# Sixteen stack rows placed at every eighth partition instead of at 16 neighbours

### What does this kernel compute?

```python
x = x + self_attn(layernorm(x))             # causal, with a linear bias per head
x = x + cross_attn(layernorm(x), ctx_1024)  # queries from x, keys and values from the context
x = x + tanh(layernorm(x) @ W @ A1 @ A2 + bias)

# inside the self attention
scores = einsum('bhqd,bhkd->bhqk', q, k) / sqrt(16) + alibi_bias_causal
out = einsum('bhqk,bhkd->bhqd', softmax(scores), v)
# the cross attention is the same without bias and mask
```

### Which lines change?

The three copies of a set go to rows 0, 8, ..., 120, to rows 4, 12, ..., 124 and to rows 1, 9, ..., 121. The two bias rows move from 32 and 33 to 2 and 3, the shift row from 96 to 127. So a score matmul contracts over 128 rows instead of 97, and a maximum matmul over 127 instead of 96; the rows between hold zeros. At the start the bias rows are first built in rows 0 and 1 of `k_stack[0]` and copied from there into both stacks, and SyncE waits for all these row settings before its first load.

```diff
-TRIPLE = (0, 16, 64)
+TRIPLE = (0, 4, 1)
+ROWSTEP = 8
 VW = HD + 1
-AUG = 32
-SHIFT = 96
+AUG = 2
+SHIFT = 127
...
-            sp.dma_start(k_stack[1][AUG:AUG + 2, :, :].bitcast(F32), k_stack[0][AUG:AUG + 2, :, :].bitcast(F32))\
-                .then_inc(sem("rows_set"), 16)
+            for p in range(2):
+                sp.dma_start(k_stack[p][AUG:AUG + 2, :, :].bitcast(F32), k_stack[0][0:2, :, :].bitcast(F32))\
+                    .then_inc(sem("rows_set"), 16)
+            sp.wait_ge(sem("rows_set"), 16 * 7)
...
                 for row, half_ in zip(TRIPLE, (0, 1, 0)):
-                    sp.dma_start(xk_stack[row:row + HD, b % 2, :, :].rearrange("r h t -> r (h t)").bitcast(F32),
+                    sp.dma_start(xk_stack[row:P:ROWSTEP, b % 2, :, :].rearrange("r h t -> r (h t)").bitcast(F32),
                                  scr_xk[half_, b % 2]).then_inc(sem("xk_stacked"), 16)
...
                     for row, half_ in zip(TRIPLE, halves):
-                        sp.dma_start(stacks[b % 2][row:row + HD, :, :].rearrange("r h t -> r (h t)").bitcast(F32),
+                        sp.dma_start(stacks[b % 2][row:P:ROWSTEP, :, :].rearrange("r h t -> r (h t)").bitcast(F32),
                                      nat[:, half_, :, :].rearrange("p a t -> p (a t)"))\
                             .then_inc(sem(f"{name}_stacked"), 16)
...
-                        pe.wait_ge(sem("rows_set"), 16 * 6)
+                        pe.wait_ge(sem("rows_set"), 16 * 7)
...
-                last = dve.tensor_copy(k_stack[0][AUG:AUG + 2, 4 * n:4 * n + 4, :].rearrange("p h t -> p (h t)"),
+                last = dve.tensor_copy(k_stack[0][0:2, 4 * n:4 * n + 4, :].rearrange("p h t -> p (h t)"),
```

### Where does the old version spend its time?

One profiled execution on the slowest core, in us unless ns is written; L12 is line 12 of the kernel. 1 busy time (PEld: TensorE's weight loads), 2 busy tenths in 40 slices (PEclk: granted clock), 3 DMA queues, 4 the chain that ended last, 5 costly groups with the idle time before them and its releaser, 6 DMA issues.

```text
span 2790.1 us, 70718 instructions
## 1 busy us (share of the span) xinstructions
PE 2495.2 (89%) x23737; PEld 2048.2 (73%) x23864; DVE 1714.9 (61%) x3714; ACT 1403.3 (50%) x3067; POOL 714.5 (26%) x1359
## 2 busy tenths in 40 slices
PE   3789999999999999999999999999999999999985
PEld 2577777777777777777777777777777777777774
DVE  3365666665666666666666566666666666656652
ACT  2245555555555545555555555555455555455542
POOL 2112222222222222222222222222222222222221
PEclk8799999999999999999999999999999999999996
DMA  3466556566556556556656655655665665665541
GB/s 74 63 89 90 88 88 96 84 90 93 82 85 96 91 83 96 84 87 96 90 83 93 92 87 87 96 89 85 96 88 81 93 95 85 92 87 87 90 76 21
DMA packets 162889, 240.65 MB, mean 86 GB/s; under 512 B 21790, under 2 KB 86030, under 8 KB 159766
## 3 DMA queue, kind: packets, MB, share of 16 engines
q1 hardware_dynamic: 161304, 239.99, 57.2%
q10 hardware_dynamic: 1536, 0.01, 0.0%
HBM read 53.12 MB, written 33.55 MB: 31 GB/s over the span
## 4 chain that ended last, share of the span: by engine, by line
PE 57%; DMA 24%; DVE 6%; SPq 4%; issue 4%; ACT 4%; ACTq 1%; POOL 0%; DVEq 0%; POOLq 0%
DMA q_stack<-q_nat 12%; PE ps_misc L474 10%; DMA ctx_in<-in_ctx 9%; PE ps_misc L488 9%; PE ps_max L540 4%; SPq L394 4%; PE ps_score L585 3%; PE ps_score L572 3%; PE ps_max L553 3%; PE ps_attend L600 3%; PE ps_max L530 3%; PE ps_score L574 3%; PE ps_score L576 3%; PE ps_misc L630 2%; PE ps_max L536 2%
## 5 line engine op out<-in xcount | busy, mean ns | idle before, releaser
L901 DVE TENSOR_REDUCE neg_max_s<-ps_max 128x2 f32<-128x512 f32 (+1 forms) x768 | 483.1, 682 | 111.3 <-PE ps_max L530 73.0
L750 ACT ACTIVATE probs<-ps_score 128x384 f32<-128x384 f32 x1024 | 470.0, 492 | 141.3 <-PE ps_score L576 135.4
L757 ACT ACTIVATE xprobs<-ps_score 120x512 f32<-120x512 f32 x512 | 295.5, 599 | 244.4 <-PE ps_score L585 237.1
L1018 POOL TENSOR_SCALAR ve_LN<-mv_LN 128x2 f32<-128x2 f32 x192 | 36.8, 191 | 1342.7 <-DVE mv_LN L923 1342.7
L574 PE MATMUL ps_score<-q_stack,k_stack 97*128 97x256 f32 x1024 | 378.1, 369 | 0.0
L909 DVE TENSOR_REDUCE neg_max_x<-ps_max 128x4 f32<-128x480 f32 x512 | 314.2, 651 | 70.3 <-PE ps_max L553 70.3
L572 PE MATMUL ps_score<-mask_k,ident_b 128*128 128x256 bf16 x1024 | 290.9, 284 | 22.6 <-DMA q_stack<-neg_max_t_s 15.0
L576 PE MATMUL ps_score<-q_stack,k_stack 97*128 97x256 f32 x1024 | 291.1, 284 | 0.0
L1044 POOL TENSOR_TENSOR res<-res,chain_n 128x512 f32<-128x512 f32 x64 | 82.4, 1288 | 605.2 <-ACT chain_n L795 605.2
L585 PE MATMUL ps_score<-xq_stack,xk_stack 97*120 97x256 f32 x1024 | 227.2, 314 | 3.5 <-DMA xq_stack<-neg_max_t_x 2.8
L574 PEld LDWEIGHTS ps_score<-q_stack,k_stack 97*128 97x128 f32 x1024 | 206.6, 202 | 1.5
(11 more groups left out here) (153 smaller groups left out, 6026.9 us busy)
## 6 DMA issues: line engine op xcount, KB each, us to landing
k_stack<-k_nat SPq DMA_DIRECT2D x192, 256.0 KB, 6.9
q_stack<-q_nat SPq DMA_DIRECT2D x192, 256.0 KB, 7.2
xq_stack<-q_nat SPq DMA_DIRECT2D x192, 256.0 KB, 6.0
xk_stack<-scr_xk SPq DMA_DIRECT2D x192, 128.0 KB, 3.7
x_in<-in_x SPq DMA_DIRECT2D x64, 256.0 KB, 3.2
scr_xk<-k_nat SPq DMA_DIRECT2D x32, 512.0 KB, 6.8
out_y<-res SPq DMA_DIRECT2D x64, 256.0 KB, 2.2
ctx_in<-in_ctx SPq DMA_DIRECT2D x32, 240.0 KB, 7.9
```

Of the source, the lines that this page charges most:

```text
L750: act.activation(probs[:, h % 8, :], bank_of("SCORE", i, b, h)[:, P:4 * P], ACT.Exp)\
L757: act.activation(xprobs[0:C, at:at + 2, :], blocks(bank_of("XSCORE", i, b, u))[0:C], ACT.Exp).then_inc(sem("xprobs_ready"), 1)
L901: dve.tensor_reduce(o, ins, AX.X, ALU.max, negate=True).then_inc(sem("max_taken"), 1)
```

### What were the times without the change?

| | before |
|---|---|
| median of 3 runs | 2786.0 us (2784.29 to 2793.15) |
| profiled execution | 2791.88 us, span 2790.1 us |
| TensorE matmul busy | 2495.2 us (89%) |
| VectorE, ScalarE, GpSimd busy | 61%, 50%, 26% |
| SyncE's DMA queue | 239.99 MB, 57.2% of 16 engines |
| granted TensorE clock, mean | 0.954 |
| chain that ended last | PE 57%, DMA 24% (q_stack<-q_nat 12%, ctx_in<-in_ctx 9%) |

### What was predicted before the run?

TensorE was taken to set the pace, its matmuls filling 89% of the span. Waits of 164 us plus 29 us of slow matmuls gave at most 193 us; with about a fifth returning, 155 us remained: 2630 us, between 2560 and 2715.

### Did it help?

The edit saved 8.1% of the run time.

| | before | after |
|---|---|---|
| median of 4 runs | 2785.14 us | 2561.35 us (2558.81 to 2563.2) |
| ratio, 95% interval | | 0.919 (0.9171 to 0.921) |
| span of the profiled execution | 2790.1 us | 2560.4 us |
| TensorE matmul busy | 2495.2 us (89%) | 2422.5 us (95%) |
| granted TensorE clock, mean | 0.954 | 0.985 |

The kernel is 8.1% faster. The same view as the earlier trace rows, now of the kernel after: the DMA view from 1400 to 1490 us, with the rate in 40 slices and the median us to landing.

A forecast was written before the change was run, and what follows sets the result against it.

The forecast's parts named there:

- Both waits vanish, 164 us: TensorE's waits for the context load (90.3 us) and the stacked queries (74.1 us) both disappear, saving 164 us.
- the forecast's 6.5 and 3.1 us for a set: Transfer time of three copies into a stack: 6.5 us at 118 GB/s before, about 3.1 us at up to 250.
- Low clock, 29 us: Twelve query projection matmuls run slowly after each context wait; 0.9 us times 31, or 29 us, go with the wait.
- A fifth to come back as other waits: About a fifth of the 193 us upper bound returns as TensorE waits for ScalarE, VectorE and small transfers, leaving 155 us.
- Copies one and three share destinations, 2880 us: Shared destinations slow every set by 1.5 us, both waits grow, 63 times 1.5 us, to 2880 us; chance of slower 0.04.
- A rate that belongs to each row, 2786 us: Each row has its own rate however rows lie, so time stays at 2786 us; chance of within 0.3% is 0.08.

### Why the forecast had the cause right and the size too small

**Cause: right, and shown.** The gain of 224 us comes from the copies into the stacks. Onto 16 neighbouring rows they ran at 109 to 120 GB/s and landed after 6 to 7 us; onto every eighth row they land after 3.6 us. TensorE's waits for the context load (queued behind them) and for the stacked queries fell from 164.4 to 4.9 us, and with these stops went stretches at half clock: matmul busy time fell by 72.7 us. Sum 232 us, span difference 229.7 us. The rows are the cause and nothing else in the change: at every second row, with the old 97 contraction rows, the kernel took 2575.0 us (0.9224 of before, interval 0.9198 to 0.9251), and with all the rest of the change kept but every copy split in two and put onto rows 16 apart it took 2887.2 us.

**Where the 69 us went.** The forecast was 2630 us: 2786, less 164 for the two waits, less 29 for matmuls at a low clock, plus a fifth of that gain, 38 us, come back as other waits. Measured were 2561.35 us, at the very bottom of the range of 2560 to 2715. Two terms failed, both in the same direction: the low clock, and the fifth that was to come back.

**Both waits vanish, 164 us: right.** The measured fall was 159.5 us. The step behind it, that a set of three copies takes 3.4 us less, holds as well: the context load behind such a set landed after 4.2 us instead of 7.9. (With KB of 1024 bytes, as the profile counts them, the forecast's 6.5 and 3.1 us for a set are 6.7 and 3.1.)

**Low clock, 29 us: too small, by 44 us.** This is the mis-sized term. The forecast priced twelve matmuls of the query projection at one context wait (2.41 against 1.48 us, 0.9 us times 31). For that projection the price was nearly right: all matmuls of its line were busy 402.7 us before and 368.8 after, 33.9 us less, or 1.1 us per wait. What it left out is the rest. The four transposes ahead of the projection took 13.8 us less, and at least 25 us went elsewhere, among it behind waits for the queries: after 9 of the 32 the clock of the next 3 us was 0.50 to 0.59. How these 25 us divide was not measured.

**A fifth to come back as other waits: wrong.** Forecast 38 us, measured about nothing. All other waits of TensorE in the trace add up to 105.4 us before (269.8 less 164.4) and 106.5 us after (111.4 less 4.9). The wait for the small transfer of the maxima grew by 4.0 us, that for the exponentials shrank by 2.4. VectorE and ScalarE, at 67% and 55% busy after, still kept up. The forecast gave no row for this term. Without it and with the clock's 72.7 us the forecast's own sum gives 2786 - 164 - 73 = 2549 us, 12 us under the measured time. Of these, 5 are the wait for the queries that is left, and 6 that the waits were read from a profiled execution of 2791.9 us but taken off a median of 2786.

**Copies one and three share destinations, 2880 us: did not occur.** They do so in the changed kernel, and copies there land after 3.6 us; with all three copies within 63 rows they landed after 3.8 to 3.9 us.

**A rate that belongs to each row, 2786 us: refuted.** The number of rows stayed 16 per copy, and a copy landed after 3.6 us instead of 6 to 7.

**Spread and distance are not the same.** With each copy split in two, rows 16 apart over the whole array took 2887.2 us at 110 to 114 GB/s, and rows four apart 2621.5 us at 156 to 167 GB/s, one run each. The Trainium skill, "SBUF — State Buffer", section "Door 1: The DMA port swizzle", counts ports by bits 2 to 4 and bit 6 of the row: four for the slow pattern and for 16 neighbours, eight for every fourth, second or eighth row. All five patterns that were timed fall to the slow or the fast side as it has them: 2887 us and 2786 us with four ports, 2621, 2575 and 2561 us with eight.

**The two halves of the change do not add up.** Spread alone, the self attention's copies gave 0.949 of the time (-143 us) and the cross attention's 1.025 (+69 us): together -74 us, while the whole change gave -224 us. With only the cross attention's copies spread, the context comes early and the keys' copies are still slow. ScalarE then waited 159.6 us to overwrite the keys' buffer (24.5 before, 43.3 with the whole change), and TensorE 114.7 us for the exponentials behind that (7.1 before, 4.7 with the whole change), with half clock after it. In the kernel before, the late context had hidden that wait. This is the traces' account; no run removed that wait alone.

### What carries over to other kernels?

Where a copy between on-chip buffers runs at a flat rate well under what other stretches of the same queue reach, look at which partitions it lands on: a copy onto 16 rows at every second or eighth partition landed after 3.6 to 3.9 us where 16 neighbours took 6 to 7, for a change of constants. Rows 16 apart brought nothing. When waits fall away, ask of every stretch behind them what ran there at a low clock, and not only of the group right behind one wait; and do not add the busy times of groups that overlap, as they count the same time twice. Try the whole set of copies before judging one: here one half alone made the kernel slower.

### What was not expected of the hardware?

- Behind each of the 31 context waits before the change (1.8 to 3.2 us) the granted clock of the next 3 us was 0.50 to 0.64. With only the self attention's copies spread, TensorE waited 31 times at the same place (0.8 to 2.6 us), and the clock was 1.00 behind 27 of these waits and 0.50 to 0.57 behind four. With rows 16 apart (waits of 2.7 to 3.3 us) it was 1.00 behind 8 of 31. So similar waits cost up to 48 us of slower matmuls in one kernel and up to 8 us in another, and the length of the wait alone does not say which; what does is open.
- 128 contraction rows instead of 97 cost nothing: the mean of the first score matmul was 365 ns with 97 rows, at every second row, and 365 ns with 128 in the full change.
- With the copies split in two and rows 16 apart, copies of eight rows moved as much as copies of 16 to neighbours (110 to 114 GB/s) with the DMA engines shown busy about half the time instead of nearly all of it.
